# Decoder layer, feed-forward attention: sums of exponentials by TensorE from the transposed exponentials, in place of ScalarE's accumulators

**Profile.** One profiled execution on the slowest core, in us unless ns is written; L12 is line 12 of the kernel. 1 busy time (PEld: TensorE's weight loads), 2 busy tenths in 40 slices (PEclk: granted clock), 3 DMA queues, 4 the chain that ended last, 5 costly groups with the idle time before them and its releaser, 6 DMA issues.

```text
span 135.4 us, 3088 instructions; the slowest of 8 cores (134.3 to 135.4 us)
## 1 busy us (share of the span) xinstructions
PE 125.4 (93%) x1152; PEld 89.8 (66%) x1152; DVE 88.5 (65%) x229; ACT 69.9 (52%) x173; POOL 79.4 (59%) x86
## 2 busy tenths in 40 slices
PE   6999699999999998999999999989889999999980
PEld 2377468997788667567757756645655665699970
DVE  0349999989797746427868867664289872376331
ACT  3042768674873628553452550500398975377640
POOL 3305955999999798899699699934303421020001
PEclk9999999999999999999999999999999999999997
DMA  4999999920000699950000000000000000000000
GB/s 111 170 240 293 304 281 333 293 79 0 2 2 5 192 236 300 315 207 0 5 0 5 0 5 0 0 5 0 0 2 0 0 5 0 0 7 0 0 0 19
DMA packets 5342, 11.56 MB, mean 85 GB/s; under 512 B 848, under 2 KB 2256, under 8 KB 5328
## 3 DMA queue, kind: packets, MB, share of 16 engines
q1 hardware_dynamic: 4896, 10.85, 27.2%
q10 hardware_dynamic: 432, 0.52, 1.7%
HBM read 11.31 MB, written 0.07 MB: 84 GB/s over the span
## 4 chain that ended last, share of the span: by engine, by line
PE 62%; DVE 13%; issue 12%; POOL 8%; ACT 3%; POOLq 0%; DVEq 0%; ACTq 0%
PE PS L576 7%; PE PS L117 7%; PE PS L619 7%; PE PS L483 5%; PE PS L517 4%; DVE xrd L1045 4%; PE PS L691 4%; PE PS L632 3%; POOL kT L1205 3%; POOL kT L1203 3%; PE PS L472 3%; PE PS L463 2%; PE PS L507 2%; ACT f_hi L911 2%; PE PS L702 2%
## 5 line engine op out<-in xcount | busy, mean ns | idle before, releaser
L890 ACT ACTIVATE arena_x<-PS 128x1024 f32<-128x1024 f32 x16 | 15.5, 1023 | 16.7 <-PE PS L576 16.7
L1041 DVE TENSOR_SCALAR arena_x<-arena_x 128x1024 f32<-128x1024 f32 x16 | 15.3, 977 | 10.6 <-ACT arena_x L890 10.6
L117 PE MATMUL PS<-idle 128*128 128x512 bf16 x51 | 15.9, 448 | 1.3 <-POOL idle L1208 1.3
L576 PE MATMUL PS<-qS,kT 32*128 32x256 f32 x256 | 16.1, 387 | 0.7 <-POOL kT L1205 0.3
L619 PE MATMUL PS<-arena_x,xv 128*32 128x256 f32 x256 | 15.4, 381 | 0.4 <-DVE arena_x L1041 0.4
L576 PEld LDWEIGHTS PS<-qS,kT 32*128 32x128 f32 x256 | 12.6, 184 | 4.2 <-issue 3.1
L1225 POOL TENSOR_TENSOR arena_a<-arena_a 128x512 f32<-128x512 f32 x8 | 10.2, 1280 | 6.7 <-DVE arena_a L1004 6.7
L619 PEld LDWEIGHTS PS<-arena_x,xv 128*32 128x32 f32 x256 | 8.0, 110 | 6.6 <-DVE arena_x L1041 1.2
L958 ACT ACTIVATE k_t<-PS,arena_a 128x128 f32<-128x128 f32 x32 | 9.1, 368 | 5.2 <-PE PS L763 5.2
L1258 POOL TENSOR_TENSOR xs_b<-arena_x 128x512 f32<-128x512 f32 x6 | 9.7, 1629 | 3.5 <-DVE arena_x L1041 3.5
L1258 POOL TENSOR_TENSOR xs<-arena_x 128x512 f32<-128x512 f32 x8 | 11.3, 1434 | 0.6 <-DVE arena_x L1041 0.6
(11 more groups left out here) (174 smaller groups left out, 286.3 us busy)
## 6 DMA issues: line engine op xcount, KB each, us to landing
arena_a<-in_experts SPq DMA_DIRECT2D x8, 514.0 KB, 9.7
arena_a<-in_pack SPq DMA_DIRECT2D x2, 512.0 KB, 9.5
arena_x<-in_pack SPq DMA_DIRECT2D x4, 256.0 KB, 11.2
arena_a<-in_pack SPq DMA_DIRECT2D x3, 256.0 KB, 9.2
xwq<-in_pack SPq DMA_DIRECT2D x1, 512.0 KB, 11.9
x_wo<-in_pack SPq DMA_DIRECT2D x1, 512.0 KB, 12.7
f_wqk<-in_pack SPq DMA_DIRECT2D x1, 512.0 KB, 13.0
fc_b<-in_fc_b SPq DMA_DIRECT2D x1, 512.0 KB, 13.5
```

Of the source, the lines that this page charges most:

```text
L117: pe.matmul(o, idle[:, 0:P], idle[:], start=True, stop=True)
L576: last = pe.matmul(PS[:, SB + i, c * S:(c + 1) * S], kT[r, n, part, ks], qS[r, n % 2, part * S:(part + 1) * S], start=(part == 0), stop=(p ...
L890: act.activation(xp[:, s % 2, 2 * m:2 * m + 2, :, :].rearrange("p i c n -> p (i c n)"), PS[:, SB + 2 * m:SB + 2 * m + 2, :].rearrange("p a ...
L1041: dve.tensor_scalar(p, p, CLIP_LO, CLIP_HI, ALU.max, ALU.min).then_inc(x_clip, 1)
```

**Old kernel.**

- time, median of 3 runs: 137.12 us (lowest 137.08)
- time of the profiled execution: 137.19 us
- its span, slowest core: 135.4 us (all cores: 134.3 to 135.4)
- busy share: PE / DVE / ACT / POOL: 93% / 65% / 52% / 59%
- chain that ended last: PE / DVE / issue / POOL / ACT: 62% / 13% / 12% / 8% / 3%
- granted clock of TensorE, mean of the cores: 0.993 to 1.000

**Computes.**

```python
def _causal_attention(nx, Wqkv, bqkv, Wo, bo):          # 16 heads of 8
    qkv = nx @ Wqkv + bqkv
    q, k, v = jnp.split(qkv, 3, axis=-1)
    ...
    scores = jnp.einsum('bqhd,bkhd->bhqk', q, k) / jnp.sqrt(jnp.float32(HEAD_DIM))
    scores = jnp.where(causal, scores, jnp.finfo(scores.dtype).min)
    attn = jax.nn.softmax(scores, axis=-1)
    out = jnp.einsum('bhqk,bkhd->bqhd', attn, v).reshape(B, S, D)
    return out @ Wo + bo
...
nx = _layernorm(x, ln1_w, ln1_b)
x = x + _causal_attention(nx, Wqkv, bqkv, Wo, bo)
nx2 = _layernorm(x, ln2_w, ln2_b)
return x + _moe_ffn(nx2, gate_W, fc1_w, fc1_b, fc2_w, fc2_b)   # top 2 of 8 experts
```

**Change tried.** The exponentials lose their accum_out. The sums are instead products of TensorE: the transposed exponentials of a head are multiplied by a 128 x 32 block that has ones in the 8 columns of the group and zeros elsewhere, so that the sum of each query comes out already transposed and repeated on the 8 rows of the head, all groups summed into one bank (DB). For groups 0 to 2 POOL first adds the two halves of the keys, for group 3 TensorE takes both. One reciprocal of that bank on VectorE replaces the reciprocals on POOL and VectorE, TensorE's transposition of them and ScalarE's copy. The product with the values is split into halves p, two of the idle matmuls go, the residual's product stands between the halves of group 3, and the banks of the sums and of the output projection are set anew.

The diff, without the declarations of semaphores and the bank numbers (OB = 2 as before, DB = 7, YB = 6):

```diff
--- before.py
+++ after.py
@@ -183,9 +183,9 @@
         .rearrange("p t g (h w) -> p t g h w", w=32)[:, :, :, :, 0:FD]
     fs = arena_x[:, 0:2048].rearrange("p (b h n) -> p b h n", b=2, h=4)
     fpT = arena_x[:, 2048:4096].rearrange("p (b j n) -> p b j n", b=2, j=8)
-    fmx, fden = sb("fmx", [P, 2, 4]), sb("fden", [P, FG, 4])
-    frd = sb("frd", [P, 4, FG, FD])
-    frc, minus = sb("frc", [P, FG, 4]), sb("minus", [P, 4])
+    fmx = sb("fmx", [P, 2, 4])
+    fones = sb("fones", [P, 2 * 32 - FD])
+    fhalf = xs[:, :, :, 0:P]
     foT, frT = sb("foT", [P, P]), sb("frT", [P, P])
 
     gate_w = sb("gate_w", [P, E])
@@ -692,11 +692,31 @@
                                         fs[:, g % 2, 2 * p + j // 2, (j % 2) * P:(j % 2 + 1) * P], ident)
                 last.then_inc(g_PT, 1)
 
-            def group_outputs(g):
+            def group_sums(g, p):
+
+                pe.wait_ge(g_ones, 3)
+                pe.wait_ge(f_std, FG)
+                c = 32 - FD - FD * g
+                if g < FG - 1:
+                    pe.wait_ge(g_half, 2 * g + p + 1)
+                else:
+                    pe.wait_ge((g_pT0, g_pT1)[p], g + 1)
+                for hh in (2 * p, 2 * p + 1):
+                    if g < FG - 1:
+                        last = pe.matmul(PS[32 * hh:32 * hh + 32, DB, 0:P], fones[:, c:c + 32],
+                                         fhalf[:, g % 2, hh, :], start=(g == 0), stop=False, skip_group_check=True)
+                    else:
+                        for t in range(NT):
+                            last = pe.matmul(PS[32 * hh:32 * hh + 32, DB, 0:P], fones[:, c:c + 32],
+                                             fpT[:, g % 2, 2 * hh + t, :], start=False, stop=(t == NT - 1),
+                                             skip_group_check=True)
+                last.then_inc(g_D, 1)
+
+            def group_outputs(g, p):
 
                 pe.wait_ge(f_vsb, NT)
-                for hh in range(4):
-                    pe.wait_ge((g_pT0, g_pT1)[hh // 2], g + 1)
+                pe.wait_ge((g_pT0, g_pT1)[p], g + 1)
+                for hh in (2 * p, 2 * p + 1):
                     for t in range(NT):
                         c = (t * FG + g) * FV_STEP - FD * g + 32 * hh
                         last = pe.matmul(PS[32 * hh:32 * hh + 32, OB, 0:P], fv[:, c:c + 32],
@@ -723,28 +743,33 @@
             keep_clock(pe, 1, bank(QK_BANK[3]))
             group_scores(2, 0)
             group_probs(1, 0)
-            group_outputs(0)
+            for p in range(2):
+                group_outputs(0, p)
             group_scores(2, 1)
             group_probs(1, 1)
             keep_clock(pe, 1, bank(QK_BANK[3]))
             group_scores(3, 0)
             group_probs(2, 0)
-            keep_clock(pe, 1, bank(QK_BANK[3]))
+            for p in range(2):
+                group_sums(0, p)
             group_scores(3, 1)
             group_probs(2, 1)
-            group_outputs(1)
+            for p in range(2):
+                group_outputs(1, p)
             group_probs(3, 0)
-            keep_clock(pe, 1, bank(QK_BANK[3]))
+            for p in range(2):
+                group_sums(1, p)
+            group_outputs(2, 0)
             group_probs(3, 1)
-            group_outputs(2)
-            pe.wait_ge(g_rd, FG - 1)
-            pe.wait_ge(g_rd3, 1)
-            pe.matmul(PS[:, SB, 0:P], frd[:].rearrange("p h g d -> p (h g d)"), ident,
-                      start=True, stop=True).then_inc(g_F, 1)
-            group_outputs(3)
-            pe.wait_ge(f_std, FG)
+            group_outputs(2, 1)
+            for p in range(2):
+                group_sums(2, p)
+            group_sums(3, 0)
+            group_outputs(3, 0)
             pe.wait_ge(m2_x2b, 1)
             pe.matmul(PS[:, YB, 0:D], ident, resid[:, 0, :], start=True, stop=False, skip_group_check=True)
+            group_sums(3, 1)
+            group_outputs(3, 1)
             pe.wait_ge(g_oT, 1)
             pe.matmul(PS[:, YB, 0:D], foT[:], f_wo[:], start=False, stop=True, skip_group_check=True).then_inc(g_Y, 1)
 
@@ -918,12 +943,13 @@
                 for hh in (2 * p, 2 * p + 1):
                     act.wait_ge(g_max, 4 * g + hh + 1)
                     act.activation(fs[:, g % 2, hh, :], PS[:, SB + hh, 0:S], ACT.Exp,
-                                   bias=fmx[:, g % 2, hh:hh + 1], scale=-1.0, accum_out=fden[:, g, hh:hh + 1]).then_inc(g_exp, 1)
+                                   bias=fmx[:, g % 2, hh:hh + 1], scale=-1.0).then_inc(g_exp, 1)
 
             def group_copy(g, p):
 
                 act.wait_ge(g_PT, 2 * g + p + 1)
-                wait(act, g_O, g - 1)
+                wait(act, g_O, 2 * (g - 1))
+                wait(act, g_half, 2 * (g - 1))
                 act.copy(fpT[:, g % 2, 4 * p:4 * p + 4, :].rearrange("p a b -> p (a b)"), bank(PT + p))\
                    .then_inc((g_pT0, g_pT1)[p], 1)
 
@@ -941,9 +967,6 @@
             group_exp(3, 0)
             group_exp(3, 1)
             group_copy(3, 1)
-            act.wait_ge(g_F, 1)
-            act.copy(frT[:], PS[:, SB, 0:P]).then_inc(g_frT, 1)
-
             act.activation(warm[:], half[:], ACT.Gelu).then_inc(p_warm, 1)
 
 
@@ -1094,7 +1117,8 @@
             def group_copy(g, p):
 
                 dve.wait_ge(g_PT, 2 * g + p + 1)
-                wait(dve, g_O, g - 1)
+                wait(dve, g_O, 2 * (g - 1))
+                wait(dve, g_half, 2 * (g - 1))
                 dve.tensor_copy(fpT[:, g % 2, 4 * p:4 * p + 4, :].rearrange("p a b -> p (a b)"), bank(PT + p))\
                    .then_inc((g_pT0, g_pT1)[p], 1)
 
@@ -1122,12 +1146,11 @@
             group_max(3, 0)
             group_max(3, 1)
             group_copy(2, 1)
-            dve.wait_ge(g_exp, 4 * FG)
-            dve.reciprocal(frd[:, :, FG - 1, :], fden[:, FG - 1, :].unsqueeze(2).to_broadcast([P, 4, FD]))\
-               .then_inc(g_rd3, 1)
             group_copy(3, 0)
-            dve.wait_ge(g_frT, 1)
-            dve.wait_ge(g_O, FG)
+            dve.wait_ge(g_D, 2 * FG)
+            dve.reciprocal(frT[:], PS[:, DB, 0:P]).then_inc(g_rd, 1)
+            dve.wait_ge(g_rd, 1)
+            dve.wait_ge(g_O, 2 * FG)
             dve.tensor_tensor(foT[:], PS[:, OB, 0:P], frT[:], ALU.mult).then_inc(g_oT, 1)
 
 
@@ -1210,7 +1233,8 @@
             for ln in (ln_c, ln_3, ln_o):
                 ln_epsilon(pool, ln)
             pool.memset(euler[:], float(np.e))
-            pool.memset(minus[:], -1.0).then_inc(p_minus, 1)
+            for c, v in ((slice(0, 32 - FD), 0.0), (slice(32 - FD, 32), 1.0), (slice(32, 2 * 32 - FD), 0.0)):
+                pool.memset(fones[:, c], v).then_inc(g_ones, 1)
             pool.memset(ones[:], 1.0).then_inc(x_ones, 1)
             pool.wait_ge(p_half, 1)
             ln_rstd(pool, ln_c)
@@ -1283,12 +1307,13 @@
 
             pool.wait_ge(ln_2.first, 1)
             pool.tensor_tensor(resid[:, 0, :], x2[:, 0, :], rows[:, 1, :], ALU.add).then_inc(m2_x2b, 1)
-            pool.wait_ge(p_minus, 1)
             for g in range(FG - 1):
-                pool.wait_ge(g_exp, 4 * g + 4)
-                pool.tensor_tensor(frc[:, g, :], fden[:, g, :], minus[:], ALU.pow).then_inc(g_rc, 1)
-                pool.wait_ge(g_rc, g + 1)
-                pool.tensor_copy(frd[:, :, g, :], frc[:, g, :].unsqueeze(2).to_broadcast([P, 4, FD])).then_inc(g_rd, 1)
+                for p in range(2):
+                    pool.wait_ge((g_pT0, g_pT1)[p], g + 1)
+                    wait(pool, g_D, 2 * (g - 1))
+                    both = fpT[:, g % 2, 4 * p:4 * p + 4, :].rearrange("p (h t) n -> p h t n", t=NT)
+                    pool.tensor_tensor(fhalf[:, g % 2, 2 * p:2 * p + 2, :], both[:, :, 0, :], both[:, :, 1, :],
+                                       ALU.add).then_inc(g_half, 1)
             ln_rstd(pool, ln_3)
 
             pool.wait_ge(d_w, 1)
```

More of the change, by code:

```diff
@@ L275, in ln2_apply @@
                               ALU.subtract, ALU.mult).then_inc(done, 1)
-    p_warm, p_idle, p_half, p_minus, g_rc, g_rd3 = sems("p_warm p_idle p_half p_minus g_rc g_rd3")
+    p_warm, p_idle, p_half = sems("p_warm p_idle p_half")
     a_W, a_wv, a_V, a_vsb = sems("a_W a_wv a_V a_vsb")
@@ L289, in build @@
         "f_wq f_qb f_lb f_T f_act f_QK f_V f_hid f_std f_zero f_vsb m2_x2b")
-    g_S, g_max, g_exp, g_rd, g_F, g_frT, g_PT, g_pT0, g_pT1, g_O, g_oT, g_Y = sems(
-        "g_S g_max g_exp g_rd g_F g_frT g_PT g_pT0 g_pT1 g_O g_oT g_Y")
+    g_S, g_max, g_exp, g_D, g_rd, g_ones, g_half, g_PT, g_pT0, g_pT1, g_O, g_oT, g_Y = sems(
+        "g_S g_max g_exp g_D g_rd g_ones g_half g_PT g_pT0 g_pT1 g_O g_oT g_Y")
     d_x3, d_res, d_T, d_nT, d_G, d_gl, d_top, d_ti, d_tf, d_w, d_e, d_one, d_g, e_bias = sems(
@@ L656, in _ @@
             outputs(XQ - 1)
-            TB, VB, SB, PT, OB, YB = 7, 2, 3, 0, 2, 7
+            TB, VB, SB, PT, OB, DB, YB = 7, 2, 3, 0, 2, 7, 6
             keep_clock(pe, IDLE_LN2, bank(TB))
@@ L1072, in _ @@
             ln2_apply(dve, ln_2, 1, resid, x2, 1, ln_2.first)
```

(2 more changed lines are left out.)

**Predicted.** The prediction took TensorE's full queue to bound the attention groups; 0.15 us ahead of the last transposition and 1.3 us behind it, about 1.4 us slower, gave 138.4 us, range 137.2 to 139.8.

**After the run.** Slower: a run takes 2.1% more time than it did.

The kernel takes 140.03 us (median, 139.59 to 140.27) where it took 137.18: 1.0209 of the time before, with a 95% interval of 1.0182 to 1.0235. It is slower by 2.8 us; that it is slower is clear, whether by more than 2% is not.

A forecast was written before the change was run, and what follows sets the result against it.

The forecast's parts named there:

- Its own terms, 0.15 and 1.3: Attention groups: 0.15 us net delay ahead of the last transposition, and 1.3 us more behind it; summed to about 1.4 us.
- the end of the sum: Whole kernel: the changes before and behind the last transposition, about 1.4 us together, were taken as the change in time.
- The transposition's delay: TensorE's queue ahead of the last transposition: 3 x 0.30 - 2 x 0.22, about 0.45 us, less 0.3 possibly hidden.
- faster exponentials: ScalarE in the attention groups: sixteen accumulator reads dropped, 1.4 us, of which 0.3 may hide TensorE's added work.
- The tail: Last transposition to output projection: 1.9 us TensorE, 0.9 reciprocal, 0.6 multiplication and handovers; 3.4 us, 1.3 more than before.
- The multiplication and the handovers: Behind the last transposition: multiplying by the reciprocal and passing between engines adds 0.6 us.
- That ScalarE does not pace the groups: Attention groups: TensorE's full queue sets the pace, so little is expected of ScalarE's 1.4 us of dropped reads.
- POOL's additions: Attention groups: POOL's additions are wanted only a group later and stay off the path; no time added.
- The prediction's way to "not slower": Attention groups: if ScalarE paced them, the last transposition comes up to 1.4 us earlier, time 137.1 us; no separate chance.
- That the clock might fall: Behind the reciprocal: TensorE idles over 1 us; if the granted clock fell to half, 141.5 us; no separate chance.

**Why the prediction was wrong.**

The prediction had 138.4 us, at most 139.8; measured are 140.03. It had the right sign and the right mechanism within the span, with sizes too small, and it left out one part altogether. The stage came out 0.6 us larger than its 1.4, the part left out is 0.8; either alone would have stayed inside the range. (Its own terms, 0.15 and 1.3 on 137.1, give 138.6 and not 138.4.)

**The main cause of the loss: what TensorE has to do before the last sums, and a reciprocal behind them that everything waits for.** In the changed kernel the stage from the transposition behind the layer norm to the output projection takes 20.3 us instead of 18.3 (medians of the cores: 16.58 + 3.73 against 16.13 + 2.16). Of the 2.0 us, 1.57 lie behind the last transposition of exponentials. The new chain there is 2.33 us of TensorE (111.66 to 113.99), 0.97 of VectorE's reciprocal, then the multiplication; beside the reciprocal only the last half of a product is left to TensorE. Before, the reciprocals were made beside other work and none stood in this part of the chain. With the last sums placed ahead of the last products and of the residual the chain is 0.88 us shorter (138.95 us); with the reciprocal cut to a quarter of its columns it is 0.48 shorter (139.05 us), until the last product bounds it. The two were not tried together, and the 0.45 us ahead of the last transposition are read from the chain, not from a run without that work.

**The step that failed first: the end of the sum was the end of the span.** The prediction added 1.4 us of the stage to the time and took the part outside the span as fixed. That part was 1.74 to 1.85 us in the runs of the kernel before and is 2.41 to 2.86 in those of the changed one, 0.8 more in the middle. Without that rise the time would have been about 139.2 us, within the range. It comes and goes with the length of TensorE's program: the changed kernel's program is 82 instructions longer, and on five of eight cores one more 16 KB packet of instructions is fetched behind the last instruction. Lengthened by a further 129 instructions at its start, the same kernel fetches that packet within the span and has 1.76 to 1.82 us beyond it; the kernel before, lengthened by 82, has a late packet too, on one core of eight, and 2.11 to 2.47 us beyond it. The Trainium skill says in "Runtime: NRT & Kernel Launch", section "Instruction fetch mechanics", that engines take their instructions in blocks of 16 KiB, 256 instructions, and that a taken branch to a block that is not at hand waits for its fetch. The trace agrees on the size, with 16 KB packets on queue 8; whether a branch is what waits for the late packet, no run here shows.

**The transposition's delay was mis-sized.** Predicted: 0.15 us, from sums and half a product of 0.30 us each, less the idle matmuls and 0.3 for faster exponentials. Measured: 0.45. Half a product took 0.45 us and the sums of a group 0.36, not 0.30 each: a product of 16 instructions takes 0.59 us, but its half of 8, which writes two of the four column blocks instead of all, 0.45. That the column blocks are why was not tried. And the faster exponentials hid 0.13, not 0.3: with the accumulator reads put back the delay was 0.58. The whole delay arises between the last two transpositions, where 0.36 + 0.45 us of new work replaced an idle matmul of 0.22 and a wait of 0.07.

**The tail was right in kind, 0.3 us short in size, and that partly by luck.** Predicted: 3.4 us from the last transposition to the projection, measured 3.67 in the chain. The reciprocal was well sized (0.9 against 0.97, by half of 1758 ns for twice the columns). The work of TensorE in front of it was not: 2.33 us instead of 1.9, as the last half's sums took 0.60 and the first half's product 0.45, for 0.30 each. The multiplication and the handovers, allowed 0.6, took 0.37, which paid half of that back.

**That ScalarE does not pace the groups was right.** It saves sixteen accumulator reads and waits 1.73 us for TensorE instead. With the reads put back, the stage took 0.13 us more, and ScalarE still waited 1.40. POOL's additions stayed off the path, as predicted: the last ends at 110.76 us, and the sums that read it start behind 111.6. The prediction's way to "not slower", with 1.4 us won on ScalarE, needed the contrary.

**That the clock might fall was not borne out.** TensorE's matmuls pause for 0.94 us ahead of the projection by the timeline, and the experts behind the projection take 21.94 us as against 21.93, at a granted clock of 1.00 on all eight cores from 115 to 135 us, 2.4 GHz.

What sets the size of the part beyond the span is shown only in part: it differs between kernels whose TensorE programs are equally long. In the profiled executions of the changed kernel, of two of its variants (the last sums first; the short reciprocal) and of the longer kernel before, the time is 0.23 to 0.25 us less than the landing of the last late packet, counted from its core's first instruction. That speaks for a size set by which core fetches late and when, and not by the longest span: in the changed kernel it is a core with a span of 136.7 us, its packet landing at 140.40 and the time 140.16, while the longest span is 137.3. With the accumulators back (1.86 to 2.06 us beyond) the time is 0.2 us longer than this would have it. Why some cores fetch that packet late, some ahead of their end and some not at all, at the same program, stays open.

**What to carry to other kernels.**

On an engine whose queue is full, a step taken from another engine is only worth what the queue gains (here ScalarE's sixteen reads were worth 0.13 us), and a step put into it costs most of its time (0.36 + 0.45 us in place of 0.29 put the last transposition 0.45 us later): look for what the last consumer waits for, and put its producers first in program order, ahead of work that can run beside the wait (here 0.88 us for moving two lines). A serial step that had been spread over a stage, such as a reciprocal, becomes path once it is gathered at the end. And compare the time with the span: when they part, the cause is outside the stage that was changed, and the instruction packets behind the last instruction are a place to look.

**What the hardware showed that was not expected.**

- The length of TensorE's program reached the time through its end: 82 instructions more brought 0.3 to 0.7 us beyond the span in a kernel whose work was unchanged, and 129 further ones took it away in the other. Where a packet of instructions came late, the time followed the landing of the last of them, and not the longest span, in four of five profiled executions.
- Waits that are already met cost TensorE's queue time: with 8 such instructions between them the idle matmuls at the start came every 0.9 us (3.17, 4.03, 4.93), where all 16 take 6.4 us without the waits; in the trace the waits stand 0.11 us apart.
- A product into two of four column blocks took 0.45 us of the chain for 8 matmul instructions; into four blocks it took 0.59 for 16. By the timeline, from the first start to the last end, the two take nearly the same: 0.63 and 0.66.
